# One block for attention and experts: the experts' weights loaded and split in attention's last steps, the combining loop written out

**Profiler page.** How to read it: one execution, slowest core, us unless ns; L and a number is a source line. 1 busy time by engine, 2 the same in 40 slices (tenths; PEclk the granted TensorE clock), 3 DMA queues, 4 the chain that set the end, 5 groups by cost and what they waited for, 6 DMA issues and landing times. The chain is left out here.

```text
span 1106.1 us, 27931 instructions
## 1 busy us (share of the span) xinstructions
PE 841.5 (76%) x8966; PEld 673.3 (61%) x9061; DVE 793.0 (72%) x2041; ACT 656.9 (59%) x1589; POOL 698.3 (63%) x775
## 2 busy tenths in 40 slices
PE   2577888888888888888888888790499999999200
PEld 1355666656666666666666666560399999999200
DVE  4597999999999999999999999654222222222385
ACT  2346566656566666656566566450577777777376
POOL 5554476667666666766666676244187777778575
PEclk9589999999999999999999999995699999999655
DMA  1554466446545654564555455303833323321365
GB/s 56 113 107 88 85 124 119 99 100 123 115 99 109 122 118 93 124 123 97 114 125 111 93 121 119 89 27 113 194 102 83 84 79 83 85 79 52 117 197 164
DMA packets 143100, 117.39 MB, mean 106 GB/s; under 512 B 15104, under 2 KB 136208, under 8 KB 142960
## 3 DMA queue, kind: packets, MB, share of 16 engines
q1 hardware_dynamic: 131856, 94.46, 39.4%
q0 software_dynamic: 8640, 17.97, 5.6%
q10 hardware_dynamic: 2464, 3.18, 1.1%
HBM read 28.03 MB, written 24.31 MB: 47 GB/s over the span
## 5 line engine op out<-in xcount | busy, mean ns | idle before, releaser
L524 ACT ACTIVATE p<-ps_exp 128x512 f32<-128x512 f32 x384 | 229.6, 599 | 254.3 <-PE ps_exp L967 199.6
L393 POOL TENSOR_TENSOR rope_sum<-rope_cos,rope_sin 128x512 f32<-128x512 f32 x128 | 162.3, 1269 | 84.9 <-DVE rope_sin L687 80.1
L651 DVE TENSOR_REDUCE row_max<-ps_max 128x2 f32<-128x512 f32 x256 | 173.5, 680 | 31.0 <-PE ps_max L944 30.7
L1247 POOL DMA_INDIRECT y_dram<-ys,dest x142 | 137.8, 970 | 48.6 <-issue 46.8
L1406 DVE SCALAR_TENSOR_TENSOR dest<-xs,expert_no 128x2 int32<-128x2 f32 x71 | 31.5, 444 | 174.6 <-PE ps_y L1482 173.6
L431 POOL DMA_INDIRECT xs_dram<-x_all,row_no x128 | 134.3, 1049 | 32.5 <-issue 31.2
L942 PE MATMUL ps_max<-k_stack,q_stack 120*128 120x256 f16 x512 | 100.8, 278 | 61.2 <-DVE row_max L654 29.8
L1482 PE MATMUL ps_y<-w_sb,hid 128*128 x1136 | 139.8, 277 | 4.3 <-DMA w_sb<-w 3.1
L1482 PEld LDWEIGHTS ps_y<-w_sb,hid 128*128 128x128 f32 x1136 | 133.7, 193 | 5.6 <-issue 4.8
L1302 ACT ACTIVATE hid<-ps_h,b_sb 128x256 f32<-128x256 f32 x284 | 111.5, 476 | 12.9 <-PE ps_h L1471 12.7
L965 PE MATMUL ps_exp<-q_stack,k_stack 121*128 121x256 f16 x512 | 98.5, 273 | 4.2 <-DMA q_stack<-neg_maxT 0.4
(11 more groups left out here) (190 smaller groups left out, 2079.5 us busy)
## 6 DMA issues: line engine op xcount, KB each, us to landing
k_stack<-parts SPq DMA_DIRECT2D x192, 128.0 KB
q_stack<-parts SPq DMA_DIRECT2D x192, 128.0 KB
xs<-xs_dram SPq DMA_DIRECT2D x71, 132.0 KB, 2.3
y<-y_dram SPq DMA_DIRECT2D x16, 512.0 KB, 4.1
k_stack<-parts SPq DMA_DIRECT2D x96, 64.0 KB
q_stack<-parts SPq DMA_DIRECT2D x96, 64.0 KB
x_in<-x SPq DMA_DIRECT2D x32, 128.0 KB, 4.1
out<-zo SPq DMA_DIRECT2D x16, 256.0 KB, 2.4
```

Of the source, the lines that this page charges most:

```text
L393: g.tensor_tensor(rope_sum[:, s], rope_cos[:, s], rope_sin[:, s], ALU.add if s else ALU.subtract).then_inc(sum_done, 1)
L524: a.activation(dst, ps_exp[:, u % 2], ACT.Exp, scale=SCALE).then_inc(exp_done, 1)
L651: v.tensor_reduce(row_max[:, b.par, 1, h:h + 2], ps_max[:, u % 2].rearrange("p (h t) -> p h t", h=2), AX.X, ALU.max).then_inc(max_done, 1)
L1247: g.indirect_dma_start(out=y_dram, out_offset=bass.IndirectOffsetOnAxis(ap=dest[:, b.slot, r:r + 1], axis=0), in_=ys[:, b.slot, r], in_off ...
```

**Starting point.**

| | before |
|---|---|
| time, median of 3 | 1108.64 us (1105.58 to 1112.98) |
| the profiled execution: its own time / its span | 1107.9 us / 1106.1 us |
| PE busy | 841.5 us (76%) |
| DVE / ACT / POOL busy | 793.0 / 656.9 / 698.3 us |
| PE busy, granted clock in 800 to 900 us | 98.99 us, 1.00 |
| PE busy, granted clock in 760 to 775 us | 0.00 us, 0.50 |
| `xs<-xs_dram`: issue to landing | 2.3 us |
| `y<-y_dram`: issue to landing | 4.1 us |

**Reference program.**

```python
x = _layernorm(x + _L0_attn_ref(x, L0_attn_W_kv, ...), axis=-1)
x = _layernorm(x + _L0_ffn_ref(x, L0_ffn_gate_w, L0_ffn_w1, L0_ffn_b1, L0_ffn_w2, L0_ffn_b2), axis=-1)

def _L0_ffn_ref(x, gate_w, w1, b1, w2, b2):
    xt = x.reshape(-1, EMBED_DIM)
    probs = jax.nn.softmax(xt @ gate_w.T, axis=-1)
    top_w, top_i = jax.lax.top_k(probs, TOP_K)
    top_w = top_w / (top_w.sum(axis=-1, keepdims=True) + 1e-09)
    h = jax.nn.gelu(jnp.einsum('td,ndh->tnh', xt, w1) + b1, approximate=False)
    out_all = jnp.einsum('tnh,nhd->tnd', h, w2) + b2
    sel = jnp.take_along_axis(out_all, top_i[:, :, None], axis=1)
    return (sel * top_w[:, :, None]).sum(axis=1).reshape(orig_shape)
```

**Change tried.** Attention and experts share one block, without the barrier between them. ScalarE issues the loads of `w1` in the step of the last batch but one and makes the high halves after the last batch's exponentials; VectorE makes the low halves in two parts in the same step; SyncE issues the loads of `b1`, `b2` and `w2` after the last batch's scores. All of these write over tiles of attention that nobody reads any more. GpSimd makes the constants and the filling ahead of the first batch. SyncE waits for the last scattered rows just before the first row load; the softmax over the experts starts before the first tile. One scatter of the last batch but one moves ahead of a normalisation. The 16 groups of the combining are written out without a loop of registers.

```diff
+class Places:
+    def __call__(self, name, shape, dt, start=None):
+        start = self.end if start is None else start
+        self.end = start + (int(np.prod(shape[1:])) * BYTES[dt] + 31) // 32 * 32
+        return self.nc.alloc_sbuf_tensor_at(name, shape, dt, offset=start)
...
+        place_at = Places(nc)
+        w1_raw = place_at("w1_raw", [C, E, HID], F32, starts["rope_cos"])
+        w1_split = place_at("w1_split", [C, E, 2, HID], F16)
+        w2_sb = place_at("w2_sb", [P, E, HC, C], F32, starts["k_stack"])
+        b2_sb = place_at("b2_sb", [P, E, C], F32, starts["x_split"])
...
@@ attention, SyncE
+                    if (b := at(0)) and b.idx == 0:
+                        sp.wait_ge(spare_made, 2)
+                        sp.dma_start(xs_dram[E * room(N):].rearrange("(r p) c -> p r c", p=P),
+                                     kept.filling[:, :]).then_inc(spare_filled, 16)
+                    if (b := at(0)) and b.idx == NB - 1:
+                        for s in range(RING):
+                            sp.wait_ge(stacked[s], STACK * len(range(s, NB, RING)))
+                        for dst, src in ((kept.b1_sb[:, :], b1T), (b2_sb..., b2...)):
+                            sp.dma_start(dst, src).then_inc(biases_in, 16)
+                        sp.wait_ge(exp_in, UNITS * NB)
+                        sp.dma_start(w2_sb[:, :, :, :], w2.rearrange("e (c p) d -> p e c d", p=P)).then_inc(w2_in, 16)
@@ attention, GpSimd
+                g.memset(kept.filling[:, :, :], 0.0).then_inc(spare_made, 1)
...
-                    if b := at(-3):
+                    if (b := at(-3)) and b.idx == NB - 2:
+                        scatter(b, 0)
                     if b := at(-2):
                         rstd1_of(b)
+                    if (b := at(-3)) and b.idx != NB - 2:
                         scatter(b, 0)
...
-                for s in range(RING):
-                    wait(pool, scattered[s], 64 * len(range(s, NB, RING)))
@@ attention, ScalarE
+                def load_w1():
+                    for s in range(RING):
+                        act.wait_ge(stacked[s], STACK * len(range(s, NB, RING)))
+                    for e in range(0, E, 2):
+                        act.dma_start(w1_raw[:, e:e + 2], w1[e:e + 2].rearrange("e d h -> d e h")).then_inc(w1_in, 16)
+                def w1_hi_of():
+                    act.wait_ge(w1_in, 16 * (E // 2))
+                    for e in range(0, E, 2):
+                        a.activation(w1_split[:, e:e + 2, 0], w1_raw[:, e:e + 2], ACT.Copy).then_inc(w1_hi, 1)
                 def step(at):
                     for s in range(UNITS):
+                        if s == 6 and (b := at(0)) and b.idx == NB - 2:
+                            load_w1()
+                        if s == 5 and (b := at(-1)) and b.idx == NB - 1:
+                            w1_hi_of()
@@ attention, VectorE
+                def w1_lo_of(*experts):
+                    for e in experts:
+                        dve.wait_ge(w1_hi, e // 2 + 1)
+                        v.tensor_tensor(w1_split[:, e, 1], w1_raw[:, e], w1_split[:, e, 0], ALU.subtract).then_inc(w1_lo, 1)
                 def step(at):
                     for s in range(UNITS):
+                        if s in (6, 11) and (b := at(-1)) and b.idx == NB - 1:
+                            w1_lo_of(*(range(0, 5) if s == 6 else range(5, 8)))
@@ experts
-        with nc.Block() as block:
+        if True:
             @block.sync
...
                 sp.wait_ge(filled, 16 * E)
                 sp.wait_ge(routed, 2)
+                for s in range(RING):
+                    sp.wait_ge(scattered[s], 64 * len(range(s, NB, RING)))
                 run_all(NR, step, -1, 4, XRING)
...
-                run_steps(sp, NGRP, step, -2, 2, CRING)
+                run_all(NGRP, step, -2, 2, CRING)
...
@@ experts, ScalarE
-                for e in range(0, E, 2):
-                    act.dma_start(w1_raw[:, e:e + 2], w1[e:e + 2].rearrange("e d h -> d e h")).then_inc(w1_in, 16)
                 fill(act, 1)
...
-                act.wait_ge(w1_in, 16 * (E // 2))
-                for e in range(0, E, 2):
-                    a.activation(w1_split[:, e:e + 2, 0], w1_raw[:, e:e + 2], ACT.Copy).then_inc(w1_hi, 1)
+                act.wait_ge(shifted, 1)
+                a.activation(prob[:, :, :], prob[:, :, :], ACT.Exp).then_inc(exp_taken, 1)
```

More of the change, by code:

```diff
@@ L28 @@
 MSCALE = 32768.0
+BYTES = {F32: 4, F16: 2, BF16: 2, I32: 4, mybir.dt.uint32: 4}
 RING = 3
@@ L58, in room, with __init__ @@
     return n + ROWS
+class Places:
+    def __init__(self, nc):
+        self.nc, self.end = nc, 0
+    def __call__(self, name, shape, dt, start=None):
+        start = self.end if start is None else start
+        self.end = start + (int(np.prod(shape[1:])) * BYTES[dt] + 31) // 32 * 32
+        return self.nc.alloc_sbuf_tensor_at(name, shape, dt, offset=start)
 class Batch:
@@ L113, in run_all, with attention @@
         step(lambda d: Batch(t + d, (t + d) // ring, (t + d) % ring, (t + d) % 2) if 0 <= t + d < nb else None)
-def attention(nc, sorted_logits, rstd1, next_row, x1_all, x, weights, tables, xs_dram, scratch):
+def attention(nc, ctx_sems, block, kept, sorted_logits, rstd1, next_row, x1_all, x, weights, tables, xs_dram,
+              w1, b1T, w2, b2):
     NB = x.shape[0]
@@ L123, in attention @@
     with ExitStack() as ctx:
+        starts = {}
         def sb(name, shape, dt):
-            return ctx.enter_context(nc.sbuf_tensor(name, shape, dt))
+            tile = ctx.enter_context(nc.sbuf_tensor(name, shape, dt))
+            starts[name] = (nc.sbuf_base - (int(np.prod(shape[1:])) * BYTES[dt] + 31) // 32 * 32)
+            return tile
         def psum(name, shape, dt):
@@ L130, in sem @@
         def sem(name):
-            return ctx.enter_context(nc.semaphore(name))
+            return ctx_sems.enter_context(nc.semaphore(name))
         def ring_sems(name):
@@ L148, in attention @@
         causal_t = sb("causal_t", [P, 4, P], BF16)
-        neghalf = sb("neghalf", [P, 2], F32)
+        neghalf = kept.neghalf
         p1 = sb("p1", [P, H, P], F32)
@@ L211, in attention @@
         row_no = sb("row_no", [P, RING, 2, RB], I32)
+        place_at = Places(nc)
+        w1_raw = place_at("w1_raw", [C, E, HID], F32, starts["rope_cos"])
+        w1_split = place_at("w1_split", [C, E, 2, HID], F16)
+        assert place_at.end <= starts["k_stack"]
+        w2_sb = place_at("w2_sb", [P, E, HC, C], F32, starts["k_stack"])
+        b2_sb = place_at("b2_sb", [P, E, C], F32, starts["x_split"])
+        assert place_at.end <= starts["x_gate"]
         weights_in = sem("weights_in")
@@ L280, in attention @@
         scattered = ring_sems("scattered")
+        spare_made = sem("spare_made")
+        spare_filled = sem("spare_filled")
+        filling_made = sem("filling_made")
+        w1_in = sem("w1_in")
+        w2_in = sem("w2_in")
+        biases_in = sem("biases_in")
+        w1_hi = sem("w1_hi")
+        w1_lo = sem("w1_lo")
         f16_proj = ps_proj[:, :].bitcast(F16)
@@ L339, in step @@
                             stack(b, 1, q_stack, at_, part)
+                    if (b := at(0)) and b.idx == 0:
[5 more added lines that the diff above has]
+                            sp.wait_ge(stacked[s], STACK * len(range(s, NB, RING)))
+                        for dst, src in ((kept.b1_sb[:, :], b1T),
+                                         (b2_sb[:, :, :].rearrange("p e c -> p (e c)"),
+                                          b2.rearrange("e c -> (e c)").partition_broadcast(P))):
+                            sp.dma_start(dst, src).then_inc(biases_in, 16)
+                        sp.wait_ge(exp_in, UNITS * NB)
+                        sp.dma_start(w2_sb[:, :, :, :], w2.rearrange("e (c p) d -> p e c d", p=P)).then_inc(w2_in, 16)
                 run_all(NB, step, -3, 4, RING)
@@ L382, in _ @@
                 assert n[0] == NCONSTS
+                g.memset(kept.filling[:, :, :], 0.0).then_inc(spare_made, 1)
+                g.memset(kept.zeros[:, :], 0.0).then_inc(filling_made, 1)
+                g.iota(kept.first_row[:, :], pattern=[[room(N), E]], base=0, channel_multiplier=0,
+                       allow_small_or_imprecise_dtypes=True).then_inc(filling_made, 1)
+                g.iota(kept.tile_row[:, :], pattern=[[ROWS, route_tiles(N)]], base=0, channel_multiplier=0,
+                       allow_small_or_imprecise_dtypes=True).then_inc(filling_made, 1)
+                pool.wait_ge(spare_made, 1)
+                g.iota(kept.filling[:, :, C:C + 1], pattern=[[2 * P, E * RB], [0, 1]], base=2 * (N + E * RB * P),
+                       channel_multiplier=2, allow_small_or_imprecise_dtypes=True).then_inc(spare_made, 1)
                 def rope_sum_of(b, n):
@@ L410, in rstd_kv_of @@
                     wait(pool, ms_made, b.idx + 1)
-                    g.tensor_tensor(rstd_kv[:, :], ms[:, :], neghalf[:, :], ALU.pow).then_inc(rstd_kv_made, 1)
```

(120 more changed lines are left out.)

28 lines of the change are left out of this document (5 added, 23 removed).

**Outcome.** The kernel now needs 3.1% less time.

The median fell from 1110.81 us to 1075.86 us (four runs each; 1074.81 to 1077.21 after), a ratio of 0.9692 with a 95% interval of 0.9651 to 0.9733.

A forecast was written before the change was run, and what follows sets the result against it. TensorE was taken to bound the experts' stage, so an earlier third tile shifts the end: 1108.6 - 19.4 (third tile) - 1.5 (combining) = 1087.7, say 1087.5 us, range 1081 to 1094; faster by over 1% with 0.93.

The forecast's parts named there:

- the pause between attention and experts: Last scatter to experts' third tile: barrier, constants, weight loads and w1's split leave it; first layer begins 14.9 us earlier.
- the 3 us taken for the whole stretch: Between attention's last scatter and the first row load: landing of scattered rows, counting and filling, estimated at 3 us.
- a 19.4: Start of the experts' third tile: about 779 instead of 798.4 us, 19.4 us earlier, taken off the kernel's time.
- The step that failed: Attention up to its last steps: no change priced; the last scatter was to leave at about 763.6 instead of 762.2 us.
- Attention's last steps: Last output copy 1.7 us later behind w1's high halves, perhaps 1 us for low halves and issues, 1.3 back from a scatter.
- The combining: After the experts: 1.5 us off the 8 groups without register waits; the 4.1 us latency of y's load stays.
- The strongest way to the other side: Experts start and stay at lower clock, costing 20 us; weight work stalls attention some 3 us; about 1112 us; slower 0.02.
- The first layers of the first two tiles: Start of the experts' stage: two first layers at the lower clock, about 5 us, before the third tile.

**Why the prediction was right in its sign and too small in its size.**

**The main cause is the pause between attention and experts, and its mechanism was forecast rightly.** The forecast took the barrier, the constants and the weights out of the pause: 3 us instead of 19.3 from the last scatter to the first row load, and 7.2 instead of 11.6 from the first layer to the third tile, together 20.7 us shorter. In the traces the first stretch fell from 19.3 to 4.3 us, and the second, with no wait for `w2`, from 11.6 to 7.2 us: together 19.4 us. What remains ahead of the first row load is the wait for the last scattered rows, 3.9 us in the trace; the 3 us taken for the whole stretch, from the 2.3 us of a row load, were 1.3 us too few. That the forecast also has a 19.4 is chance: there it is how much earlier the third tile begins, after 1.4 us that attention's end was to lose. The third tile began 26.9 us earlier. The 30.7 us between the traces are thus 7.5 at attention's end, 19.4 in the pause and the first two tiles, and 3.8 behind the third tile's start.

**The step that failed: that attention runs as before up to its last steps.** The sum took attention's last scatter to come 1.4 us later; it came 7.5 us earlier (754.65 instead of 762.17 us), as the last product with V ended 8.2 us earlier (736.96 instead of 745.19). Attention went from 21.77 to 21.40 us a batch though none of its work had changed, because the tiles that the change keeps for the experts are allocated ahead of attention's and move those to other addresses in SBUF. With nothing but 32 bytes of padding ahead of attention's tiles, the kernel before took 1098.49 us instead of 1109.89; with attention's tiles at the very addresses of the changed kernel 1096.64 instead of 1108.98. So addresses alone are worth 11 to 12 us in the kernel before, and as much of the 34.95 if they are worth the same in the changed kernel, whose batches take as long as with the addresses alone (21.40 and 21.38 us). The allocation stands in the changed kernel; the forecast gave addresses no price.

**How the addresses act.** The keys and queries of each batch are stacked by 18 DMAs within SBUF. In the kernel before, the stack and its source began 32 bytes past a multiple of 64; in both faster placements they began at a multiple of 64. Packets of 1,024 bytes then took a mean of 75.7 and 75.8 ns instead of 78.8 (78.4 in a second trace of the kernel before), and TensorE, which needs the stacked queries at the start of a batch's scores, waited about 10 us for them instead of 23. VectorE, the busiest engine of attention, was busy for 533.2 of the 550 us from 130 to 680 us in the kernel before and for 541.3 us with the padding; it has little idle time left to lose. A saving of 3 to 4% in a transfer that is just too late went together with 1% of the kernel. Not shown is which property of the addresses counts. A multiple of 64 is argued from two faster placements and one slower one; other tiles moved with the stacks, and no run separates them.

The Trainium skill, "DMA: Bandwidth & Descriptors", section "How a descriptor splits into AXI transactions", counts beats of 32 bytes and lets a transfer that does not start at a multiple of 256 bytes begin at the multiple below. From that page an estimate for 1,024 bytes is 33 beats in the kernel before (32 bytes past a multiple), 34 with 32 bytes of padding (64 past) and 38 at the changed kernel's addresses (192 past). By it neither placement should have been faster than the kernel before, and they were faster by 11.4 and 12.3 us, with cheaper packets; the measurement decides.

**Attention's last steps.** The forecast delayed the last output copy by 1.7 us behind the splitting of `w1`; the copy waited 1.6 us. From the end of the last product with V to the last scatter's end the traces show 17.7 us instead of 17.0, so attention's last steps lost 0.7 us where the forecast had 1.4, which counts the scatter that moved ahead. But the forecast took for granted that the early place of this split buys something. With the load and the split of `w1` moved back behind attention, still without a barrier, the kernel took 1075.69 us, the same within the spread of the runs: the 2 MB and the split fit under the last scatters, the counting, the filling and the landing of the last rows. What counts is that this work, and the filling, need not wait for a barrier.

**Barrier or weights.** With the barrier alone put back, the changed kernel took 1085.38 us, 9.5 us more by the medians: the filling then starts at 759.4 instead of 749.8 us, behind the last scatters instead of under them, and the pause up to the first row load is 12.6 us. Of the 15.0 us that this pause lost, 8.3 thus go with the barrier, and the other 6.7 come from the loads, the split and the constants moved ahead of it; 4.4 us more, behind the first layer, come from `w2` being there. The 6.7 us hold with a barrier only: without one, the early place of `w1` saved no measurable time.

**The combining** was forecast at 1.5 us for a loop written out; from the last indirect store to the end the traces differ by 2.6 us (71.3 and 68.7). In the group shown the load is issued 0.43 us after a store instead of 0.78, and most of ScalarE's wait for `y` stays (22.8 us instead of 25.3). No run isolates this part.

**The strongest way to the other side**, a stretch of the experts at the lower granted clock long enough to cost 20 us, did not come: the clock is at 0.50 over the pause in both traces, and after the change up to 769 us. The first layers of the first two tiles took 5.2 us where the forecast had about 5, and TensorE is busy for all of 775 to 800 us after the change at a granted clock of 1.00.

**What to carry to other kernels.**

A change that allocates something ahead of other tiles moves them all; before crediting a gain, or a loss, to the change's idea, pad the old kernel to the new addresses and time that. Where two stages are separated by a barrier, ask first which work behind it could run under the last transfers ahead of it: here that was worth some 9.5 us, while hoisting a load and its split still further, into the previous stage's last steps, saved nothing that the times show.

**What was not expected of the hardware.**

32 bytes of padding made the kernel 1.05% faster (1098.49 against 1109.89 us; ratio 0.9895, 0.9876 to 0.9914). A packet on SyncE's queue then takes a mean of 55.7 ns instead of 58.1 in the stretch from 130 to 680 us, with the DMA engines busy about half of the time in both (0.52 and 0.53). Which of the moved tiles makes the difference is not shown.
